# A two-layer graph convolution on one core: the last clear of four blocks of sums moved behind the last store of new rows

## The chip, the cores and the metric

One core of a Trainium2 chip runs the kernel. The metric is the device time of one execution in microseconds (us); a difference of 0.2%, 1.6 us, is about what a measurement of this kernel can tell from no change. The engines are called PE (matrix products), DVE (vector), ACT (scalar), POOL (which also issues indirect gathers) and SP (which only issues DMA transfers here).

## The reference

A graph has 3125 nodes with 128 features each and 50000 edges, sorted by their destination. Each edge has a source, a destination, one of four types and a weight. With `h = max(layernorm(x), 0)` and the weights scaled to 0..1, two layers of one form follow:

```python
def _rgcn_conv(x, src, dst, edge_type, edge_weight, W, root, bias):
    xj = x[src]
    m = jnp.zeros((xj.shape[0], W.shape[2]), dtype=x.dtype)
    for r in range(W.shape[0]):
        mask = (edge_type == r).astype(x.dtype)[:, None]
        m = m + mask * (xj @ W[r])
    m = m * edge_weight[:, None]
    out = jax.ops.segment_sum(m, dst, num_segments=x.shape[0])
    return out + x @ root + bias
...
h = jax.nn.relu(_rgcn_conv(x, src, dst, edge_type, ew, W1, root1, b1))
h = _rgcn_conv(h, src, dst, edge_type, ew, W2, root2, b2)
```

The result is the input plus the second layer's output.

## The kernel before

The order of sums is turned round: for each node and each edge type the weighted source rows are summed first, and the four sums of a node are then multiplied by the four weight matrices. The sums lie in one SBUF tensor, `sums`, 128 features on the partitions by 4 types by 3200 nodes (25 blocks of 128 nodes; `LAST` is block 24, of which only 53 nodes exist).

The edges are cut into tiles of 128 and groups of four tiles. Four groups make a lap, for the four slots of the buffer `gathered`. Each layer runs 24 laps and a remainder. For each tile the 128 source rows come from a table in HBM (`rows[0]` for layer 0, `rows[1]` for layer 1):

- mostly by an indirect gather, which POOL issues (line 414, `gather_tile`): four tiles in slot 0, three in the others. POOL fills a slot again once PE has summed the group that was in it (line 421). In some laps one or two tiles of slot 0 are fetched row by row instead, by SP (line 304, `gather_rowwise`, 32 rows ahead of each block's store) and by ACT;
- in slots 1 to 3 one tile is gathered on PE itself, as a product of one-hot matrices (DVE, line 764) with the table in SBUF (line 1040); DVE joins the two halves of the result (line 775).

PE then multiplies each tile by a matrix that ACT has built from the edges' weights (line 995) into a window of sums, and DVE adds the window to `sums` (line 740). A block whose sums are complete is multiplied by the weights (line 1095). In layer 0 ACT writes the new rows (line 565, semaphore `staged`), and SP stores each block to `rows[1]` (line 367; the last, 53 rows, at line 386; semaphore `stored`).

Every engine works down a list written out by hand, and semaphores order the engines. At the change of layers these waits matter:

- POOL starts the gathers of layer 1 only when all 25 stores of layer 0 have landed (line 438). ACT waits for the same before its second lap (line 607).
- `sums` has to be zero again for layer 1. SP clears it four blocks at a time, 1 MB in each transfer, from a zeroed buffer: behind the store of blocks 3, 7, ..., 23 (line 371, semaphore `sums_released`). ACT clears block 24. DVE waits for all six clears (line 895) after it has built the one-hot matrices of the first lap of layer 1 and ahead of its first join and its first addition to `sums`.
- SP goes on with the flag that tells whether the edges are irregular (line 387; here they are not), the wait for all stores (line 388), the branch (line 396), and the row fetches of layer 1.

The functions that the change touches, and what calls them:

Of the kernel before, what the change touches and what calls it, by code (L numbers as in the profile page):

```python
# [28 lines left out]
P = 128  # L29
# [3 lines left out]
R = 4  # L33
BLOCKS = -(-N_NODES // P)
# [25 lines left out]
CLEARED_BLOCKS = 4  # L60
# [10 lines left out]
def gnn_kernel(nc, x_rows, x_blocks, src, rowwise_src, act_row_src, dst, window_base, edge_type, edge_weight, constants,  # L71
# [11 lines left out]
    with ctx:  # L83
        def sb(name, shape, dt=fp32):
            return ctx.enter_context(nc.sbuf_tensor(name, shape, dt))
# [14 lines left out]
        sums_of = sums[:, :].rearrange("p (r n) -> p r n", r=R)  # L100
# [47 lines left out]
        zeros = sb("zeros", [P, BCOLS])  # L148
# [90 lines left out]
        def finish_sems(tag):  # L239

            return {name: sem(f"{name}_{tag}") for name in
                    ("sums_released", "rows_turned", "cols_taken", "rooted", "multiplied", "staged", "stored")}

        regular_finish = [finish_sems(f"regular{l}") for l in range(2)]
# [4 lines left out]
        def flag_value(eng):  # L249

            eng.wait_ge(flag_ready, 1)
            return eng.value_load(irregular_flag[0:1, 0:1], min_val=0, max_val=1)
# [5 lines left out]
        LAST = BLOCKS - 1  # L258
# [8 lines left out]
        def chunk_of(dram, c):  # L267
            return dram[c * PER_CHUNK * P:(c + 1) * PER_CHUNK * P, :].rearrange("(b p) f -> p b f", p=P)
# [32 lines left out]
        def fetch_row(eng, l, start, table, buffer, p, done):  # L301

            row = row_bytes[l][ds(start, ROW_BYTES)].rearrange("(o f) -> o f", o=1)
            eng.dma_start(table[p:p + 1, buffer, :].bitcast(mybir.dt.uint8), row).then_inc(done, 16)  # L304

        def row_starts(engine, index, i, p, run):
            _, loaded = nc.values_load_multi_w_load_instructions(  # L307
                index[i:i + 1, p:p + run], engines=[engine], min_val=0, max_val=(N_NODES - 1) * ROW_BYTES,
                skip_runtime_bounds_check_because="the row of a source node, an index of the gathers as well")
            return list(loaded)  # L310

        def rowwise_buffer(l, i):
            return (l * len(ROWWISE_LAPS[0]) + i) % 2
# [8 lines left out]
        def chunk_cols(c):  # L322
            return slice(c * PER_CHUNK * F, (c + 1) * PER_CHUNK * F)

        @block.sync
        def _(sp):
            sp.dma_start(src_sb[:, :], src).then_inc(src_loaded, 16)
            for c in range(CHUNKS):
                sp.dma_start(x_sb[:, chunk_cols(c)], x_blocks[:, chunk_cols(c)]).then_inc(x_loaded[c], 16)
            sp.dma_start(constants_sb[:, 0:FIRST_CONSTANTS], constants[:, 0:FIRST_CONSTANTS]).then_inc(constants_loaded, 16)  # L330
            sp.dma_start(dst_sb[:, :], dst).then_inc(edges_loaded, 16)
            sp.dma_start(type_sb[:, :], edge_type).then_inc(edges_loaded, 16)
            sp.dma_start(base_sb[:, :], window_base).then_inc(edges_loaded, 16)
            sp.dma_start(rowwise_index[:, :], rowwise_src).then_inc(rowwise_indexed, 16)
            sp.dma_start(act_row_index[:, :], act_row_src).then_inc(rowwise_indexed, 16)
            for c in range(CHUNKS):

                sp.wait_ge(rows_by_act, c + 1)
                sp.dma_start(chunk_of(rows[0], c), h_rows[0][:, chunk_cols(c)].rearrange("p (b f) -> p b f", f=F)
                             ).then_inc(rows_stored, 16)  # L340
            sp.wait_ge(raw_gathered[RAW_GROUPS - 1], 16 * GROUP)
            for l, (w, root, b) in enumerate(((W1, root1, b1), (W2, root2, b2))):
                sp.dma_start(W_sb[l][:, :], w).then_inc(params_loaded, 16)
                sp.dma_start(root_sb[l][:, :], root).then_inc(params_loaded, 16)
                sp.dma_start(b_sb[l][:, :], b.partition_broadcast(P)).then_inc(params_loaded, 16)
            sp.dma_start(constants_sb[:, FIRST_CONSTANTS:], constants[:, FIRST_CONSTANTS:]).then_inc(last_constants_loaded, 16)

            def gather_rowwise(l, first, count):
                values = []
                for row in range(first, min(first + count, P * len(ROWWISE_LAPS[l]))):  # L350
                    i, p = row // P, row % P
                    if p == 0:
                        buffer = rowwise_buffer(l, i)
                        if i >= 2:

                            sp.wait_ge(windows_summed[l], ROWWISE_LAPS[l][i - 2] * SLOTS + 1)
                        elif l == 1:
                            sp.wait_ge(windows_summed[0], ROWWISE_LAPS[0][i - 2 + len(ROWWISE_LAPS[0])] * SLOTS + 1)
                    if not values:
                        run = min(INDEX_RUN - p % INDEX_RUN, first + count - row)  # L360
                        values = row_starts(mybir.EngineType.SP, rowwise_index, i, p, run)
                    fetch_row(sp, l, values.pop(0), rowwise_rows, rowwise_buffer(l, i), p, rowwise_gathered[l][i])

            def store_block(l, fin, b):
                made, goes = (h_rows[1], rows[1]) if l == 0 else (out_sb, out_rows)
                sp.wait_ge(fin["staged"], b + 1)
                sp.dma_start(goes[ds(b * P, P), :], made[:, ds(b * F, F)]).then_inc(fin["stored"], 16)
                if fin is regular_finish[0] and (b + 1) % CLEARED_BLOCKS == 0:

                    first = b + 1 - CLEARED_BLOCKS  # L370
                    sp.dma_start(sums_of[:, :, first * P:(b + 1) * P],
                                 zeros[:, None, 0:CLEARED_BLOCKS * P].to_broadcast([P, R, CLEARED_BLOCKS * P])
                                 ).then_inc(fin["sums_released"], 16)

            def store(l, fin):
                made, goes = (h_rows[1], rows[1]) if l == 0 else (out_sb, out_rows)
                if fin is regular_finish[l]:
                    gather_rowwise(l, 0, 2 * ROWWISE_PER_LAP[l])
                    for b in range(LAST):
                        gather_rowwise(l, (b + 2) * ROWWISE_PER_LAP[l], ROWWISE_PER_LAP[l])  # L380
                        store_block(l, fin, b)
                else:
                    with sp.Fori(0, LAST) as b:
                        store_block(l, fin, b)
                sp.wait_ge(fin["staged"], BLOCKS)
                sp.dma_start(goes[LAST * P:N_NODES, :], made[0:LAST_NODES, LAST * F:]).then_inc(fin["stored"], 16)
                flag = flag_value(sp) if fin is regular_finish[l] else None
                sp.wait_ge(fin["stored"], 16 * BLOCKS)
                return flag

            sp.wait_ge(row_starts_ready, 2)
            sp.wait_ge(rows_stored, 16 * CHUNKS)
            sp.wait_ge(zeros_ready, 1)
            for l in range(2):
                flag = store(l, regular_finish[l])
                with sp.If(flag != 0):
                    store(l, again_finish[l])
# [247 lines left out]
        def _(dve):  # L645
# [78 lines left out]
            def window_cols(lap):  # L724

                windows = slice(lap * SLOTS * PER, min((lap + 1) * SLOTS, GROUPS) * PER)
                _, firsts = nc.values_load_multi_w_load_instructions(
                    base_sb[0:1, windows], engines=[mybir.EngineType.DVE], min_val=0, max_val=N_NODES - 1,
                    skip_runtime_bounds_check_because="the first edge's destination node, a row of the result")
                return list(firsts)  # L730
# [522 lines left out]
```

## Time and profile before

| | us |
|---|---|
| median of 3 runs | 806.15 (805.7 to 806.48) |
| profiled execution, its own time | 805.43 |
| its span, first to last instruction | 803.6 |
| PE busy | 723.2 (90%) |
| DVE busy | 669.4 (83%) |
| POOL busy | 593.5 (74%) |
| ACT busy | 572.3 (71%) |

The span is what the trace shows; the time of that execution is 1.83 us longer. Busy time is summed over both layers, and it does not tell which engine sets the end; the chain of work that ended last and the waits do. The granted TensorE clock was 0.993 of full speed over the span. Times in the rows are microseconds from the span's start unless marked ns.

### The profile page before, as it was taken

Reading aid. Unit: us, or ns where it says so; the run is one execution under the profiler, and the core shown is the slowest. Engines: PE = TensorE matmul, PEld = TensorE weight load, DVE = VectorE, ACT = ScalarE, POOL = GpSimd, SP = SyncE. Lnnn points to the kernel's source line nnn. Section 1 sums busy time; section 2 is a strip of 40 time slices with the busy share of each in tenths; the row PEclk is TensorE's granted clock in tenths of the full one; section 3 lists DMA queues with packets and bytes.
Section 4 is the critical chain, followed back from the end, with each engine's and each line's share of the span. In section 5 each row is a group of like instructions: output and inputs, shape, how many; then the busy total and the mean of one; then the engine's idle time right before and its main releaser. Section 6 shows DMA issues by size and latency. Waiting matters only on the chain.

```text
span 803.6 us, 21993 instructions
## 1 busy us (share of the span) xinstructions
PE 723.2 (90%) x5829; PEld 699.2 (87%) x5829; DVE 669.4 (83%) x1023; ACT 572.3 (71%) x1731; POOL 593.5 (74%) x631
## 2 busy tenths in 40 slices
PE   0489999999999989999978899899889989989997
PEld 0489899989999979999868899889889989889886
DVE  7878888988998879889368888889889888879982
ACT  7787777777877758778377677667767767758661
POOL 7777777777777777777647777777777777777774
PEclk9999999999999999999989999999999999999999
DMA  7422232232232232232222222222222222222221
GB/s 239 127 54 60 61 115 59 62 112 59 63 112 62 60 110 60 62 111 60 57 88 55 58 59 60 59 63 62 59 62 60 59 60 62 59 59 60 63 60 46
DMA packets 41292, 58.67 MB, mean 73 GB/s; under 512 B 13788, under 2 KB 27088, under 8 KB 41168
## 3 DMA queue, kind: packets, MB, share of 16 engines
q0 software_dynamic: 19968, 40.93, 19.5%
q1 hardware_dynamic: 19008, 15.60, 6.2%
q8 instruction: 47, 0.77, 0.4%
q10 hardware_dynamic: 2192, 0.73, 0.4%
q14 instruction: 77, 0.63, 0.3%
HBM read 46.08 MB, written 4.84 MB: 63 GB/s over the span
## 4 chain that ended last, share of the span: by engine, by line
POOL 42%; PE 22%; issue 18%; DVE 7%; SPq 5%; DMA 4%; ACT 1%; DVEq 0%; POOLq 0%
POOL gathered L414 42%; PE gather_ps L1040 9%; PE window_ps L995 6%; SPq L304 4%; DVE source_onehot L764 3%; DMA gathered<-rows,src_sb 3%; PE edge_ps L1040 2%; PE block_ps L1095 2%; SPq L307 1%; ACT h_rows L478 1%; PE block_ps L1075 1%; PE block_ps L1107 1%; DMA rows<-h_rows 1%; PE block_ps L1073 1%; DVE gathered L775 1%
## 5 line engine op out<-in xcount | busy, mean ns | idle before, releaser
L414 POOL DMA_INDIRECT gathered<-rows,src_sb x608 | 574.9, 946 | 196.2 <-issue 180.9
L764 DVE TENSOR_TENSOR source_onehot<-other_block_ps,constants_sb 128x1664 fp32r<-128x1664 f32 (+1 forms) x276 | 497.9, 1818 | 19.9 <-PE edge_ps L1040 13.7
L533 ACT ACTIVATE select<-constants_sb,key 128x96 f32<-128x96 f32 x766 | 224.9, 364 | 152.3 <-PE window_ps L995 132.5
L541 ACT ACTIVATE select<-select,weight,minus_weight 128x96 f32<-128x96 f32 x766 | 298.0, 457 | 30.9 <-issue 5.4
L1040 PE MATMUL gather_ps<-parts,source_onehot 128*128 128x256 f32 x2300 | 311.7, 290 | 1.1 <-DVE source_onehot L764 1.1
L1040 PEld LDWEIGHTS gather_ps<-parts,source_onehot 128*128 128x128 f32 x2300 | 286.4, 193 | 2.2 <-DVE source_onehot L764 2.2
L995 PE MATMUL window_ps<-select,gathered 128*128 128x96 f32 x1492 | 201.0, 277 | 37.1 <-DMA gathered<-rows,src_sb 30.3
L995 PEld LDWEIGHTS window_ps<-select,gathered 128*128 128x128 f32 x1492 | 185.0, 194 | 47.5 <-issue 27.4
L1040 PE MATMUL edge_ps<-parts,source_onehot 128*128 128x256 f32 x1150 | 158.0, 292 | 6.5 <-DVE parts L783 5.1
L740 DVE TENSOR_TENSOR sums<-sums,window_ps 128x96 f32 x392 | 98.4, 251 | 77.2 <-PE window_ps L995 52.0
L1040 PEld LDWEIGHTS edge_ps<-parts,source_onehot 128*128 128x128 f32 x1150 | 145.4, 195 | 11.3 <-DVE parts L783 5.6
L775 DVE TENSOR_REDUCE gathered<-gather_ps 128x128 f32<-128x256 f32 x92 | 38.6, 420 | 27.4 <-PE gather_ps L1040 26.7
L1095 PE MATMUL block_ps<-W_sb,sums 128*128 128x128 f32 x368 | 48.6, 275 | 0.0
L1095 PEld LDWEIGHTS block_ps<-W_sb,sums 128*128 128x128 f32 x368 | 44.8, 192 | 0.0
L1055 PE MATMUL other_block_ps<-constants_sb,source_cols 128*128 128x128 f32 x138 | 23.8, 282 | 0.1
L1075 PE MATMUL block_ps<-root_sb,block_cols 128*128 128x128 f32 x92 | 20.2, 300 | 0.0
L775 DVE TENSOR_REDUCE gathered<-edge_ps 128x128 f32<-128x256 f32 x46 | 19.2, 418 | 0.0
L408 POOL DMA_INDIRECT h_rows<-x_rows,src_sb x16 | 15.4, 963 | 5.0 <-issue 4.6
L995 PE MATMUL window_ps<-select,h_rows 128*128 128x96 f32 x32 | 7.4, 428 | 12.9 <-DVE select L851 7.3
L995 PEld LDWEIGHTS window_ps<-select,h_rows 128*128 128x128 f32 x32 | 7.0, 331 | 13.2 <-DVE select L851 7.4
L565 ACT ACTIVATE h_rows<-block_ps 128x128 f32<-128x128 f32 x23 | 6.3, 274 | 14.4 <-PE block_ps L1095 14.2
L1075 PEld LDWEIGHTS block_ps<-root_sb,block_cols 128*128 128x128 f32 x92 | 14.0, 190 | 2.8
(92 smaller groups left out, 216.5 us busy)
## 6 DMA issues: line engine op xcount, KB each, us to landing
rowwise_rows<-rows SPq DMA_DIRECT2D x1536, 0.5 KB
act_rows<-rows ACTq DMA_DIRECT2D x1024, 0.5 KB
gathered<-rows,src_sb POOLq DMA_INDIRECT x608, 2.6
sums<-zeros SPq DMA_DIRECT2D x6, 1024.0 KB
x_sb<-x_blocks SPq DMA_DIRECT2D x5, 320.0 KB, 5.7
rows<-h_rows SPq DMA_DIRECT2D x5, 320.0 KB, 2.7
rows<-h_rows SPq DMA_DIRECT2D x24, 64.0 KB
out_rows<-h_rows SPq DMA_DIRECT2D x24, 64.0 KB
```

The source lines that it names most:

```text
L304: eng.dma_start(table[p:p + 1, buffer, :].bitcast(mybir.dt.uint8), row).then_inc(done, 16)
L414: nc.gpsimd.indirect_dma_start(out=gathered[:, s, k, :], out_offset=None, in_=rows[l], in_offset=bass.IndirectOffsetOnAxis(ap=src_sb[:, t: ...
L533: last = nc.scalar.activation(select[:, s, k, :], numbers[:, 0:COLS], ACT.Abs, bias=key[:, ds(g * GROUP + k, 1)], scale=-1.0)
L541: last = nc.scalar.activation(select[:, s, k, :], select[:, s, k, :], ACT.Relu, bias=weight[:, ds(g * GROUP + k, 1)], scale=minus_weight[: ...
L740: nc.vector.tensor_tensor(its_sums, its_sums, window_ps[s % 2][:, j * COLS:(j + 1) * COLS] .rearrange("p (r n) -> p r n", r=R), ALU.add).t ...
L764: nc.vector.tensor_tensor(source_onehot[:, blocks, :], sources_ps[:, None, k * P:(k + 1) * P].to_broadcast([P, count, P]), node_id[:, bloc ...
L775: nc.vector.tensor_reduce(out=gathered[:, s, GROUP - 1, :], in_=gather_ps[MATMUL_SLOTS.index(s)][:, 0:PARTS * F].rearrange("p (q f) -> p f ...
L995: return nc.tensor.matmul(window_ps[s % 2][:, j * COLS:(j + 1) * COLS], gathered[:, s, k, :] if rows_of is None else rows_of, select[:, s, ...
L1040: last = nc.tensor.matmul(gather_ps[q // len(HALVES)][:, 0:PARTS * F], source_onehot[:, b, :], parts[l][:, b, :, :].rearrange("p q f -> p ...
L1055: last = nc.tensor.transpose(sources_ps[:, k * P:(k + 1) * P], source_cols[:, k:k + 1].to_broadcast([P, P]), identity[:, :])
L1075: nc.tensor.matmul(product[:, 0:F], block_cols[:, :], root_sb[l][:, :], start=(l == 1), stop=False).then_inc(fin["rooted"], 1)
L1095: last = nc.tensor.matmul(product[:, 0:F], sums_of[:, r, b * P:(b + 1) * P], W_sb[l][:, r * F:(r + 1) * F], start=False, stop=(r == R - 1))
```

## The change

The clear of blocks 20 to 23 is no longer issued by SP between the store of block 23 and that of block 24. SP now stores block 24, waits until all 25 stores have landed, and then issues this clear. The five clears before it stay where they were, and DVE still waits for all six.

```diff
+            def clear_sums(fin, b):
+
+                first = b + 1 - CLEARED_BLOCKS
+                sp.dma_start(sums_of[:, :, first * P:(b + 1) * P],
+                             zeros[:, None, 0:CLEARED_BLOCKS * P].to_broadcast([P, R, CLEARED_BLOCKS * P])
+                             ).then_inc(fin["sums_released"], 16)
+
             def store_block(l, fin, b):
                 made, goes = (h_rows[1], rows[1]) if l == 0 else (out_sb, out_rows)
                 sp.wait_ge(fin["staged"], b + 1)
                 sp.dma_start(goes[ds(b * P, P), :], made[:, ds(b * F, F)]).then_inc(fin["stored"], 16)
-                if fin is regular_finish[0] and (b + 1) % CLEARED_BLOCKS == 0:
-
-                    first = b + 1 - CLEARED_BLOCKS
-                    sp.dma_start(sums_of[:, :, first * P:(b + 1) * P],
-                                 zeros[:, None, 0:CLEARED_BLOCKS * P].to_broadcast([P, R, CLEARED_BLOCKS * P])
-                                 ).then_inc(fin["sums_released"], 16)
+                if fin is regular_finish[0] and (b + 1) % CLEARED_BLOCKS == 0 and b + 1 < LAST:
+                    clear_sums(fin, b)
...
                 sp.wait_ge(fin["staged"], BLOCKS)
                 sp.dma_start(goes[LAST * P:N_NODES, :], made[0:LAST_NODES, LAST * F:]).then_inc(fin["stored"], 16)
+                if fin is regular_finish[0]:
+
+                    sp.wait_ge(fin["stored"], 16 * BLOCKS)
+                    clear_sums(fin, LAST - 1)
                 flag = flag_value(sp) if fin is regular_finish[l] else None
                 sp.wait_ge(fin["stored"], 16 * BLOCKS)
                 return flag
```

## Rows read from the trace of the kernel before

**Rows 1.** The page, part 4: the chain that ended last, shares by engine.

```profile
POOL 42%; PE 22%; issue 18%; DVE 7%; SPq 5%; DMA 4%; ACT 1%; DVEq 0%; POOLq 0%
```

**Rows 2.** Grouped lines of POOL, 409 to 804: count, busy, mean; idle before, releasers.

```profile
L414 POOL DMA_INDIRECT gathered<-rows,src_sb x309 | 291.6, 944 | 104.9 <-issue 93.4 <-DMA rows<-h_rows 11.0 <-PE window_ps L995 0.6
```

**Rows 3.** The chain in order of time at the change of layers: start, duration, what.

```profile
403.72 0.29 ACT h_rows L565
...
404.02 5.27 DMA rows<-h_rows
...
409.56 0.94 POOL gathered L414
```

**Rows 4.** SP's queue in order of time, 386 to 412: start, duration, transfer.

```profile
403.29 0.62 SPq L371 DMA_DIRECT2D sums<-zeros  x1
404.02 0.41 SPq L386 DMA_DIRECT2D rows<-h_rows  x1
```

**Rows 5.** Stretches: length, each engine's busy time; last, clock, DMA share, GB/s.

```profile
404.40:407.40 3.00, 0.73 (x4) 0.74 (x5) 3.00 (x3) 2.55 (x9) 0.00 (x0) 0.90 0.94 342
...
407.80:408.90 1.10, 1.10 (x8) 1.10 (x7) 0.48 (x1) 1.10 (x5) 0.00 (x0) 0.50 0.07 22
408.90:409.00 0.10, 0.10 (x2) 0.10 (x2) 0.00 (x0) 0.10 (x2) 0.00 (x0) 0.50 0.04 10
...
801.10:802.40 1.30, 0.00 (x0) 0.00 (x0) 0.00 (x0) 0.00 (x0) 0.00 (x0) 1.00 0.07 20
802.40:802.50 0.10, 0.00 (x0) 0.00 (x0) 0.00 (x0) 0.00 (x0) 0.00 (x0) 1.00 0.02 5
...
294.80:295.10 0.30, 0.00 (x0) 0.00 (x0) 0.00 (x0) 0.00 (x0) 0.04 (x1) 1.00 0.05 15
```

**Rows 6.** SP's queue in order of time, 795 to the end.

```profile
800.40 0.26 SPq L386 DMA_DIRECT2D out_rows<-h_rows  x1
```

**Rows 7.** The page, part 6: issues, KB each, median us from issue to landing.

```profile
rows<-h_rows SPq DMA_DIRECT2D x5, 320.0 KB, 2.7
```

**Rows 8.** Waits of SP's queue, 386 to 430: total, times, longest.

```profile
SPq L396 <- DMA rows<-h_rows: 3.4, 1, 3.4
```

**Rows 9.** SP's queue in order of time around two clears of layer 0.

```profile
172.33 0.62 SPq L371 DMA_DIRECT2D sums<-zeros  x1
...
288.68 0.63 SPq L371 DMA_DIRECT2D sums<-zeros  x1
292.91 3.19 SPq L304 DMA_DIRECT2D rowwise_rows<-rows  x10
```

**Rows 10.** SP's queue in order of time, start of layer 1.

```profile
410.60 37.43 SPq L304 DMA_DIRECT2D rowwise_rows<-rows  x96
458.22 0.39 SPq L367 DMA_DIRECT2D out_rows<-h_rows  x1
```

**Rows 11.** DVE in order of time, 403 to 418.

```profile
415.37 0.41 DVE L775 TENSOR_REDUCE gathered<-edge_ps 128x128 f32<-128x256 f32 x1
```

**Rows 12.** POOL in order of time, beside a clear and in layer 1; idle before.

```profile
288.90 0.95 POOL L414 DMA_INDIRECT gathered<-rows,src_sb  x1 [0.30 <-issue]
290.15 0.94 POOL L414 DMA_INDIRECT gathered<-rows,src_sb  x1 [0.30 <-issue]
...
430.78 0.94 POOL L414 DMA_INDIRECT gathered<-rows,src_sb  x1 [0.30 <-issue]
```

**Rows 13.** Line 414, 409 to 804: time from a gather's issue to its landing.

```profile
DMA to landing us min/median/max: 2.5/2.5/2.7
```

**Rows 14.** The chain in order of time in layer 0, two gathers beside clears.

```profile
175.14 4.49 DMA gathered<-rows,src_sb
...
288.90 6.13 DMA gathered<-rows,src_sb
```

**Rows 15.** PE in order of time, start of layer 1; idle before and its end.

```profile
415.99 1.10 PE L995 MATMUL window_ps<-select,gathered 128*128 128x96 f32 x8 [2.46 <-DMA gathered<-rows,src_sb]
...
421.44 1.03 PE L995 MATMUL window_ps<-select,gathered 128*128 128x96 f32 x8
...
432.21 1.10 PE L995 MATMUL window_ps<-select,gathered 128*128 128x96 f32 x8 [1.23 <-DMA gathered<-rows,src_sb]
```

## The prediction

> **What bounds the kernel now.** I read the chain of work that ended last first. Over the span POOL's gathers are its largest share, 42% [rows 1]; in the second layer they are nearly all of it. The grouped POOL line of that stretch says why: 309 gathers of 944 ns, with 104.9 us of idle time, of which 93.4 is the engine's own issue gap, 0.6 waits for PE and 11.0 is one wait for a store of new rows [rows 2]. (291.6 + 93.4 + 0.6) us over 309 is 1.248 us a gather, from 409.56 to the end of the last at 795.1. So once the first gather of layer 1 has started, POOL runs at a fixed pace to 8.5 us before the end of the span. What sets the end is *when that first gather starts*.
>
> The chain across the change of layers shows that [rows 3]. ACT stages the last block of layer 0 at 403.72 + 0.29, SP issues its store at 404.02, this store takes 5.27 us to land, and POOL starts 0.26 us later, at 409.56. In that 5.27 us nothing else on the chain moves.
>
> Why 5.27? The SP queue in order of time has the clear of four blocks of sums issued at 403.29, 0.62 us long, and the last store right behind it at 404.02 [rows 4]. The stretches of DMA traffic then show two phases [rows 5]: from 404.4 to 407.4 the engines are 94% busy at 342 GB/s (3.00 us, 1.03 MB: the 1 MB clear), and from 407.8 to 408.9 the share is 0.07, about one engine of 16, at 22 GB/s. The second phase is the last store: 53 rows of 512 bytes one after the other on one engine, which begin only when the clear in front of them on the same queue is over. Its last packets fall in 408.9 to 409.0; landing at 404.02 + 5.27 = 409.29 is some 0.34 us behind.
>
> **The change, part by part.**
>
> *Taken from between the last two stores: the clear.* SP is free 0.62 us sooner, which is worth nothing at the issue: the last store waits for ACT's staged block until 404.0 either way [rows 3, 4]. What it does change is the queue: the store's packets have no megabyte ahead of them. The nearest row of a store of 53 rows with an empty queue is the last store of layer 1: issued at 800.40 [rows 6], traffic at 0.07 and 20 GB/s in 801.1 to 802.4, and one packet's worth (5 GB/s over 0.1 us) in 802.4 to 802.5 [rows 5]. So the last packet is 2.03 us behind the issue. With the same 0.34 us to landing that makes 2.37 us, and the store lands at 404.02 + 2.37 = 406.39. The 64 KB store ahead of it does not stand in the way: it is the same pair of stores.
>
> Bounds: the issue instruction lasted 0.26 us there and 0.41 us here [rows 4, 6]; if that 0.15 us is real work, landing takes 2.52 us. The five 320 KB stores of the start took 2.7 us from issue to landing [rows 7], the slow bound. The fast bound is a landing 0.2 us behind the last packet, 2.23 us. So POOL starts 2.57 to 3.04 us earlier; I take 2.90 (5.27 - 2.37), since the 800.40 store is the same transfer.
>
> *Added: SP's wait for all stores, ahead of the clear.* Behind it on SP are the clear, the flag's load, the branch, and the row fetches of layer 1. SP waited at this point before too, 3.4 us, until the same landing [rows 8], so the wait itself is not new; the order is. The clear now goes out at about 406.4, the flag's load behind it instead of under the wait. After a clear in layer 0 SP's next fetch came late: the clear issued at 288.68 for 0.63 us was followed by a fetch at 292.91, a gap of 3.6 us [rows 9]. From 406.4 + 0.63 + 3.6 the fetches start at about 410.6, as before (410.60, 1.3 us behind the landing [rows 3, 10]); if the flag's load and the branch add as much again as those 1.3 us, at 411.9. That is free: SP issues its first 96 fetches in 37.43 us and then has nothing until the store at 458.22 [rows 10], 10.2 us of cover.
>
> *Moved: the clear, 3.1 us later, beside the first gathers.* Two things wait on this transfer or share its engines.
>
> DVE waits for all clears just before it joins the first matmul-gathered tile. It does so at 415.37, and no idle time stands ahead of this instruction [rows 11]: now the wait is over long before. The work ahead of it (one-hot matrices, paced by PE's pieces) does not hang on the stores, so DVE comes to the wait at 415.4 again. The clear took its traffic from 1.1 us to about 4.5 us behind its issue [rows 4, 5]. With gathers between, the clear issued at 288.68 had its stretch of traffic over by 294.8 to 295.1 [rows 5], 6.4 us. So it lands at 406.4 + 4.8 to 6.8 = 411.2 to 413.2, and 2 to 4 us of cover are left. Cost: nothing. If that cover were gone, the join and the first window's addition would be late by the excess.
>
> The Trainium skill speaks against this part: DMA: Bandwidth & Descriptors, Rules for kernel authors, says to issue a DMA early, compute, and wait on its semaphore late. By that rule a clear issued 3.1 us later would give cover away for nothing and the sum would be 0 or a loss; the rows above show 12.1 us between its issue and the wait now, of which it needs at most 6.8.
>
> The first gathers now meet the clear. POOL's own pace does not suffer: beside the clear of 288.68 it issued gathers at 288.90 and 290.15, some 0.95 us each as ever [rows 12]. Landing does: the median is 2.5 us [rows 13], but the gather of 288.90 took 6.13 us and the one of 175.14, 2.81 us behind the clear of 172.33, took 4.49 [rows 9, 14], that is 6.4 and 7.3 us behind the clear's issue. PE's first window needs the fourth gather, issued 3.74 us behind the first. After: first gather 406.66, fourth 410.40, landed at 412.9 undisturbed, or by 406.4 + 7.3 = 413.7 behind the clear. PE waited 2.46 us for it until 415.99 [rows 15], so PE is there at 413.53: its window moves by 2.1 to 2.5 us, not by 2.9. The missing 0.4 to 0.8 us come back at PE's next wait for a gather, 1.23 us at 432.21 [rows 15]: with POOL 2.9 us ahead the gather is there for a window at 429.3, and PE, free at 430.98 before, comes by 428.9 at the latest.
>
> *Sum.* -2.90 at the first gather, 0 at POOL's pace, 0 for SP, DVE and PE: the profiled execution's 805.43 us becomes 802.5. The median of the runs is 806.15, 0.72 above that one; taken from it, 803.25. I forecast 803.2.
>
> **The rivals.**
>
> *A: as above*, 803.2; own range 802.6 to 804.2 (the bounds 2.57 to 3.04, and about 0.5 us for the spread of the medians). Chance 0.70.
>
> *B: part of it is given back.* The first windows, held behind the clear, leave PE less far ahead than POOL, and at a lap with fewer gathers, where POOL catches up with PE, it waits for a slot. POOL waits for PE twice in layer 1, 0.6 us in all [rows 2], so this is possible; against it stands PE's wait at 432.21, and later ones like it. Price: the 0.8 us by which PE is short, up to twice that: 804.0 to 804.9. Chance 0.10. In the Trainium skill, DMA: Bandwidth & Descriptors, Issuing engines are not separate DMA queues, says that transfers from any engine interleave on the same 16 DMA engines; the 6.13 us landing agrees.
>
> *C: the last store lands no sooner*, because its 5.27 us are its own and not the queue's (a slow single engine, or the table it writes). For it: one engine only, at 22 GB/s. Against it: that phase is 1.3 us of the 5.27, starts as the clear ends, and the same store took 2.03 us to its last packet at 800.40. Time 806.15. Chance 0.11.
>
> *D: slower, by DVE's wait for the clear.* It is seen if the clear lands after 415.4, 9.0 us behind its issue. It then delays the join of the first group's neighbour, PE's window of that group (done at 422.5 [rows 15]) and POOL's eighteenth gather, which needs that slot: 430.78 before [rows 12], 427.9 now. A join (0.41 us) and a window (1.1 us) must fit ahead: it costs POOL something only from a landing at 426.4, cancels the gain at 429.3, and is slower by 1.6 us from 430.9, 24.5 us behind the issue, which would make 807.8 or more. No clear in the trace took a third of that. Chance 0.05.
>
> The last 0.04 is for what I don't see, split between no change and slower.
>
> **How the numbers follow.** No change is within 0.2%, 1.6 us, of 806.15. Faster: A and 0.08 of B, 0.78. Same: C, 0.02 of B, 0.02 of the rest, 0.15. Slower: D and 0.02, 0.07. The range has A and B: 802.5 to 804.9; C, D and the rest, 0.20, are left out.
>
> **What would show it.** Right: the last store issued at about 404.0 and POOL's first gather at 406.4 to 407.0; one-engine traffic ahead of the 1 MB stretch and not behind it; the clear issued at about 406.4; PE's first window of layer 1 at 413.5 to 414; DVE's join still at about 415.4; 309 gathers in 385.6 us; the span about 800.7. Wrong: a first gather still near 409.5 (C), POOL waits for PE well above 0.6 us (B), idle time of DVE ahead of line 775 at the start of layer 1 (D).

## The result, and the profile after

| | before | after |
|---|---|---|
| median of 7 runs, us | 806.42 (805.7 to 806.76) | 803.39 (802.44 to 804.15) |
| profiled execution, its own time, us | 805.43 | 802.44 |
| its span, us | 803.6 | 800.6 |

The ratio is 0.9962, with a 95% interval from 0.9953 to 0.9971: the change takes off 2.3 to 3.8 us. The forecast was 803.2 us, in a range of 802.5 to 804.9.

Lines of `after` lie a few numbers further down: the gathers are line 421, DVE's join is 782, the last store 389, the clear 367.

The chain in order of time at the change of layers, to be read beside [rows 3]:

```profile
403.95 2.38 DMA rows<-h_rows
406.33 0.26 issue
406.58 0.94 POOL gathered L421
```

The last store is issued 0.07 us earlier than before and lands in 2.38 us instead of 5.27, so POOL starts at 406.58 instead of 409.56, 2.98 us sooner. The SP queue in order of time shows the new order, beside [rows 4, 10]:

```profile
403.95 0.26 SPq L389 DMA_DIRECT2D rows<-h_rows  x1
406.34 0.62 SPq L367 DMA_DIRECT2D sums<-zeros  x1
411.06 37.01 SPq L304 DMA_DIRECT2D rowwise_rows<-rows  x96
455.30 0.39 SPq L374 DMA_DIRECT2D out_rows<-h_rows  x1
```

SP's row fetches begin 0.46 us later than before, at 411.06, and still end at 448.07, 7.2 us ahead of the store that follows them. The stretches of traffic (DMA share and GB/s are the last two columns) are turned round, beside [rows 5]:

```profile
404.80:405.80 1.00, 0.00 (x0) 0.00 (x0) 1.00 (x1) 0.84 (x4) 0.00 (x0) 1.00 0.07 22
...
407.50:410.50 3.00, 2.56 (x21) 2.30 (x20) 2.77 (x3) 2.87 (x10) 2.08 (x4) 1.00 0.97 339
```

The one-engine phase comes first, right behind the store's issue, and the megabyte follows it, beside the first gathers. POOL's grouped line from 404 on, beside [rows 2], and its last gather:

```profile
L421 POOL DMA_INDIRECT gathered<-rows,src_sb x309 | 291.6, 944 | 102.0 <-issue 94.0 <-DMA rows<-h_rows 8.1
```

```profile
791.22 0.94 POOL L421 DMA_INDIRECT gathered<-rows,src_sb  x1 [0.30 <-issue]
```

The same 309 gathers at the same 944 ns; of the idle time only the wait for the stores has changed, 8.1 us for 11.0. The last gather starts at 791.22 and ended the list at 794.22 before: 3.00 us, all that was gained at the start of the layer. Behind it the last store is issued 5.63 us later (6.18 before) and the span ends 3.75 us behind that (3.20 before), which cancel.

### The profile page after: what moved, and what is told of

It reads as the page before. It is cut to its first block, busy times and chain, and to the rows that moved or that the text cites. A ratio compares the mean times of both kernels' runs of the same rounds, so it can differ in the third digit from the quotient of the medians.

```text
span 800.6 us, 21993 instructions
## 1 busy us (share of the span) xinstructions
PE 719.8 (90%) x5829; PEld 695.5 (87%) x5829; DVE 669.5 (84%) x1023; ACT 572.4 (71%) x1731; POOL 593.3 (74%) x631
## 4 chain that ended last, share of the span: by engine, by line
POOL 42%; PE 21%; issue 18%; DVE 7%; SPq 6%; DMA 2%; ACT 2%; ACTq 1%; DVEq 0%
POOL gathered L421 42%; PE gather_ps L1047 9%; PE window_ps L1002 6%; SPq L304 4%; DVE source_onehot L771 3%; PE edge_ps L1047 2%; PE block_ps L1102 2%; DMA gathered<-rows,src_sb 1%; SPq L307 1%; PE block_ps L1114 1%; ACT h_rows L485 1%; PE block_ps L1082 1%; PE block_ps L1080 1%; DVE gathered L782 1%; ACTq L304 1%
## 5 line engine op out<-in xcount | busy, mean ns | idle before, releaser
L1002 PE MATMUL window_ps<-select,gathered 128*128 128x96 f32 x1492 | 201.7, 278 | 36.2 <-DMA gathered<-rows,src_sb 26.5
L1047 PE MATMUL edge_ps<-parts,source_onehot 128*128 128x256 f32 x1150 | 155.4, 289 | 6.3 <-DVE parts L790 5.1
L1047 PEld LDWEIGHTS edge_ps<-parts,source_onehot 128*128 128x128 f32 x1150 | 143.1, 192 | 10.7 <-DVE parts L790 5.6
```

What stands on the lines that cost most here:

```text
L1002: return nc.tensor.matmul(window_ps[s % 2][:, j * COLS:(j + 1) * COLS], gathered[:, s, k, :] if rows_of is None else rows_of, select[:, s, ...
L1047: last = nc.tensor.matmul(gather_ps[q // len(HALVES)][:, 0:PARTS * F], source_onehot[:, b, :], parts[l][:, b, :, :].rearrange("p q f -> p ...
```

## The experiments

All kernels of a group ran on one chip beside the kernel before, whose median was 805.63 in the first group (a0, e1, e2, e4), 807.12 in the second (e3, e5, e6, e7) and 805.79 in the third (e8 to e11). So ratios are compared, not medians of different groups.

| | run | median us | ratio to before (95%) |
|---|---|---|---|
| a0 | the change again | 802.71 | 0.9965 (0.9951 to 0.9979) |
| e1 | clear behind the last store, no wait | 802.82 | 0.9974 (0.9963 to 0.9985) |
| e2 | two clears ahead of the last store | 808.77 | 1.0038 (1.0024 to 1.0052) |
| e3 | no last clear | 803.91 | 0.9961 (0.9947 to 0.9974) |
| e4 | the change, last store over 16 engines | 801.75 | 0.9954 (0.9940 to 0.9967) |
| e5 | clear from ACT's queue | 807.01 | 0.9997 (0.9988 to 1.0006) |
| e6 | clear behind 32 row fetches | 806.37 | 0.9988 (0.9979 to 0.9997) |
| e7 | clear behind 64 row fetches | 819.16 | 1.0144 (1.0128 to 1.0159) |
| e8 | e4, last result rows as 48 + 5 | 801.89 | 0.9949 (0.9931 to 0.9967) |
| e9 | order of before, last store from ACT's queue | 805.72 | 0.9997 (0.9981 to 1.0012) |
| e10 | e9, clear in four transfers | 804.36 | 0.9978 (0.9963 to 0.9994) |
| e11 | before, last store over 16 engines | 804.43 | 0.9980 (0.9965 to 0.9995) |

**a0, the change again.** 

> The changed kernel once more, beside the others of this group. The theory (call it Q: the last store's packets stand behind the clear's megabyte on SP's queue, and POOL's start sets the end) expects what was seen: first gather of layer 1 at about 406.6, about 803.4 us, 3.0 below the kernel before.

The ratio repeats, and the first gather starts at 406.96, 2.65 us behind the store's issue at 404.31: 2.38 to land, 0.26 to start.

**e1, the order without the wait.**

```diff
                 if fin is regular_finish[0]:
-                    sp.wait_ge(fin["stored"], 16 * BLOCKS)
                     clear_sums(fin, LAST - 1)
```

> The clear is issued right behind the last store, without the wait for the stores. Q: only the order on the queue matters, so the store lands 2.4 us behind its issue as in the changed kernel, first gather at 406.6, about 803.4 us; the clear's traffic then lies in about 405.4 to 408.5, ahead of most of the gathers. Rival E (engines): the store is slow because the clear is in flight at the same time, whatever their order; then its one engine still shares with the clear, it lands 4 to 5 us behind its issue, first gather at 408 to 409.3, 805 to 806 us.

The SP queue and the chain:

```profile
404.07 0.26 SPq L389 DMA_DIRECT2D rows<-h_rows  x1
404.37 0.62 SPq L367 DMA_DIRECT2D sums<-zeros  x1
```

```profile
404.07 2.37 DMA rows<-h_rows
...
406.70 0.95 POOL gathered L420
```

The clear is issued 0.30 us behind the store and is in flight while the store's rows still move; the store lands in 2.37 us all the same. The order does the work; the wait adds nothing that can be told, as the interval of e1 overlaps that of a0.

**e2, the cost doubled.**

```diff
-                if fin is regular_finish[0] and (b + 1) % CLEARED_BLOCKS == 0:
+                if fin is regular_finish[0] and (b + 1) % CLEARED_BLOCKS == 0 and b != 19:
+                    for last in ((19, 23) if b == 23 else (b,)):
...
```

> The kernel before with the suspected cost doubled: the clear of blocks 16 to 19 is taken from behind block 19's store and put between the last two stores as well, so 2 MB stand ahead of the last store. Q: another megabyte at 342 GB/s is 3.07 us, and the second issue (0.62 us) runs in its shadow: the last store lands about 8.3 us behind 404.0, first gather at about 412.6, about 809.5 us. Rival C (the store's 5.27 us are its own): first gather still at 409.6, about 806.4 us.

SP's queue and the chain:

```profile
403.94 1.31 SPq L371 DMA_DIRECT2D sums<-zeros  x2
405.29 1.19 SPq L386 DMA_DIRECT2D rows<-h_rows  x1
```

```profile
405.29 7.67 DMA rows<-h_rows
```

Two clears take SP 1.31 us to issue, so here the store's issue does move, to 405.29; POOL starts at 405.29 + 7.67 + 0.26 = 413.22, and the medians are 3.14 us apart. A second megabyte costs about what the first one did; C is out.

**e3, no last clear.**

```diff
-                if fin is regular_finish[0]:
-
-                    sp.wait_ge(fin["stored"], 16 * BLOCKS)
-                    clear_sums(fin, LAST - 1)
...
-                    dve.wait_ge(regular_finish[0]["sums_released"], 16 * clears_so_far(LAST - 1))
+                    dve.wait_ge(regular_finish[0]["sums_released"], 16 * clears_so_far(LAST - 2))
```

> The changed kernel without the last clear; blocks 20 to 23 keep layer 0's sums, and DVE waits for five clears. It shows what the clear still costs. Theory Q (the clear is wholly hidden behind the first gathers): first gather at 406.6 and about 803.4 us, as with it; PE's first window can come up to 0.5 us sooner without moving the end. Rival G (the first gathers lose to the clear and it is carried to the end): 0.5 to 1 us faster than the changed kernel, 802.4 to 802.9 us.

This run leaves out the zeroing of blocks 20 to 23, so it is a probe and no usable kernel. Its 0.9961 is that of the change itself (0.9962 and 0.9965): behind the last store the clear costs nothing that can be told, with an interval of about 1.1 us to either side. This is against rival B.

**e4, the rest of the landing.**

```diff
-        rows = [... for l, n in enumerate((NODES, N_NODES))]
+        rows = [... for l, n in enumerate((NODES, NODES))]
...
+                if l == 0:
+                    sp.dma_start(goes[LAST * P:NODES, :], made[:, LAST * F:]).then_inc(fin["stored"], 16)
```

> The changed kernel with the table of new rows padded to whole blocks, so that the last store of layer 0 moves 128 rows (64 KB, the rows behind the 53 real ones are never read) over 16 engines, not 53 rows over one. Q, and that what is left of the landing is the one-engine phase of 1.3 us: the traffic takes 0.4 to 0.6 us as for the 64 KB stores, landing about 1.6 us behind the issue, first gather at about 405.8, about 802.6 us. Rival F (what is left is the fixed time of a store): landing stays at about 2.4 us, about 803.4 us.

The chain in order of time:

```profile
403.87 1.53 DMA rows<-h_rows
...
405.67 0.94 POOL gathered L424
```

Almost two and a half times the bytes land in 1.53 us instead of 2.38: the phase on one engine is worth 0.85 us, and the median falls by 0.96 against a0 in the same group. This version is below both kernels.

**e11, that store without the move.** The wide store put into the kernel before.

> The kernel before, the clear still between the last two stores, with only the last store of layer 0 widened to 128 rows over 16 engines. Theory: the store still waits for the clear's megabyte and saves only its one-engine phase, so it lands about 4.3 us behind its issue, first gather at 408.6, 0.9 us faster, ratio 0.9989. Rival (the one-engine store, not the clear, is what costs): the whole 3 us are gained, ratio 0.9962.

The chain again:

```profile
404.08 4.18 DMA rows<-h_rows
...
408.52 0.94 POOL gathered L417
```

Landing falls from 5.27 to 4.18, and the ratio is 0.9980. So the 5.27 us are made of about 1.5 for any such store (e4), 0.85 to 1.09 for being on one engine, and 2.65 to 2.89 for the megabyte ahead.

**e5, the clear on another queue.**

```diff
                 new_block(l, fin, LAST - 1, other_block_ps)
+                if l == 0:
+                    act.wait_ge(zeros_ready, 1)
+                    act.dma_start(sums_of[:, :, (LAST - CLEARED_BLOCKS) * P:LAST * P],
+                                  ...).then_inc(fin["sums_released"], 16)
                 new_block(l, fin, LAST, turned_ps)
```

> The clear is issued from ACT's queue, at about the time at which SP issued it before (about 403.3), and SP's queue holds the stores alone. It keeps the clear in flight beside the last store but takes it off the store's queue. Theory Q in its narrow form (only the order on one queue): store lands 2.4 us behind its issue, first gather at 406.6 to 407.0 (ACT's issue may hold the last block by some 0.3 us), about 803.6 us. Rival E (shared engines, packet by packet): the store's 53 packets take turns with the clear's on that one engine, so it lands 3.5 to 4.5 us behind its issue, first gather at 407.8 to 408.8, 804.6 to 805.6 us.

The chain in order of time:

```profile
404.92 0.29 ACT h_rows L568
405.22 5.17 DMA rows<-h_rows
...
410.65 0.94 POOL gathered L417
```

Only stores stood on SP's queue here, and the last one landed as late as before. The transfers by queue (packets, MB, share of 16 engines) say how, first in 402 to 410 and then in 408 to 411. A packet is one record of traffic: 2 KB of the clear, or one row of 512 bytes of the store; the store's 54 are its 53 rows and 4 bytes more.

```profile
q10 hardware_dynamic: 528, 1.05, 35.8%
```

```profile
q10 hardware_dynamic: 76, 0.12, 11.2%
q1 hardware_dynamic: 54, 0.03, 3.7%
```

All of the store's 53 rows (q1) lie behind 408, and their trickle goes on to 410.1 at about 20 GB/s, while the clear (q10) is all but over at 408.4 (share 0.79 in the 0.4 us before, 0.12 in the 0.4 us behind). The store's first packet came at 408.37, 3.15 us behind its issue, when 508 of the clear's 512 packets of 2 KB had started. So in this run the store stood behind all but the last of the clear, though on another queue. Both rivals of this run's expectation missed, the narrow form of the prediction's own cause among them.

**e9, the other way round.** The clear on SP as before, the last store on ACT's queue.

```diff
                     act.wait_ge(fin["staged"], b + 1)
+                    if fin is regular_finish[0] and b == LAST:
+                        act.dma_start(rows[1][LAST * P:N_NODES, :], h_rows[1][0:LAST_NODES, LAST * F:]
+                                      ).then_inc(fin["stored"], 16)
```

> The order of before, the clear on SP at 403.3, but the last store issued from ACT's queue right behind its block, at about 404.1. Theory O (order of arrival at the engine, whatever the queue, as the run with the clear on ACT's queue has it): the store stands behind the whole clear again, landing about 5 us behind its issue, first gather at about 409.6, ratio 1.000. Rival Q in its narrow form (order on one queue only): landing 2.4 us, first gather 406.8, 3 us faster, ratio 0.9965. Rival E (packets take turns): landing 3.5 to 4 us, 1 to 2 us faster.

The chain in order of time:

```profile
403.78 5.55 DMA rows<-h_rows
...
409.58 0.94 POOL gathered L415
```

5.55 us, and no gain: a queue of its own did not let the store land sooner. But the packets did not simply go in the order of issue. By queue, in 406.1 to 408 and then in 408 to 409:

```profile
q1 hardware_dynamic: 202, 0.38, 58.1%
q10 hardware_dynamic: 12, 0.01, 1.1%
```

```profile
q10 hardware_dynamic: 42, 0.02, 7.0%
```

The store's first packet (q10) came at 406.13, 2.35 us behind its issue, against 0.75 us (404.70) in the changed kernel. Then 12 of its packets ran while the clear (q1) was still in flight, most of them 0.11 us apart, and the other 42 behind it, 0.023 us apart. Theory O has the landing right, and rival E the turns between the packets; neither has both.

**e10, the clear in four.** As e9; the clear of blocks 20 to 23 is four transfers, one for each type.

> As the run with the store on ACT's queue, with the last clear cut into four transfers of 256 KB (about 0.75 us of traffic each). If an engine takes turns between the queues by whole transfers: the store waits for one quarter, landing 2.8 to 3.3 us behind its issue, first gather at 407.0 to 407.5, about 2.3 us faster, ratio 0.9972. If it goes by order of arrival over all queues: behind two to three quarters, landing about 4 us, 1.2 us faster. If the store is behind all four: 0, ratio 1.000.

SP's queue around the store, and the chain:

```profile
403.73 3.04 SPq L377 DMA_DIRECT2D sums<-zeros  x4
```

```profile
404.48 3.96 DMA rows<-h_rows
```

The packets by queue in 406.2 to 407.1:

```profile
q1 hardware_dynamic: 170, 0.30, 89.0%
q10 hardware_dynamic: 34, 0.02, 6.8%
```

SP issued the four transfers at 403.73, 404.29, 404.93 and 405.58, so the store, issued at 404.48, had two of them ahead. Its first packet came at 405.70, 1.22 us behind its issue, when 137 of the clear's 512 packets had started (a quarter is 128), and its last at 408.07, when 485 had. So the store (q10) waited for about one quarter and then ran beside the others (q1), packets of the fourth among them, which was issued 1.10 us behind it. The landing of 3.96 us is the figure that the expectation had for the order of arrival (about 4), but by luck: neither that order nor turns by whole transfers (2.8 to 3.3) is what the packets show. The medians are 1.43 us apart, the interval of the ratio is 0.5 to 3.0 us.

**e6 and e7, the clear later still.** Both take it out of layer 0's list and put it among SP's row fetches of layer 1, which DVE's wait then meets.

```diff
-                    gather_rowwise(l, 0, 2 * ROWWISE_PER_LAP[l])
+                        gather_rowwise(l, 0, 32)
+                        clear_sums(regular_finish[0], LAST - 1)
+                        gather_rowwise(l, 32, 32)
```

(e7: 64 fetches first.)

> The changed kernel with the last clear later still: SP issues it behind the first 32 row fetches of layer 1, at about 420, so it lands at about 425. The cover that the prediction worked out: seen by DVE from 414 to 415.4 on, paid by POOL only from a landing at about 426.4. Theory (POOL's lead of most of a lap hides it): DVE waits some 10 us, POOL's gathers go on at 1.248 us, about 803.4 us, at most 1 more. Rival D (DVE's wait is on the path as soon as it is seen): about 10 us more, 813 us.

> The last clear behind the first 64 row fetches, at about 432, landing at about 437. Theory: POOL is held from a landing at 426.4 on, so by about 10 to 11 us less what later slack gives back: 811 to 814 us, and POOL shows one wait for PE of about that size. Rival D (paid in full from 414 on): 23 us more, about 826 us. Rival (hidden even here): 803.4 us.

DVE's first join and PE's window behind it in e6, in order of time:

```profile
425.46 0.42 DVE L784 TENSOR_REDUCE gathered<-edge_ps 128x128 f32<-128x256 f32 x1 [10.40 <-DMA sums<-zeros]
```

```profile
426.04 2.00 PE L1004 MATMUL window_ps<-select,gathered 128*128 128x96 f32 x8 [8.04 <-DVE gathered L784]
```

POOL's waits for PE from 404 on, in e6 and in e7 (total, times, longest):

```profile
POOL gathered L423 <- PE window_ps L1004: 4.1, 9, 1.7
```

```profile
POOL gathered L423 <- PE window_ps L1004: 15.6, 4, 12.8
```

In e6 the clear landed at 425.4 and DVE waited 10.40 us; POOL waited 4.1 us for PE in that execution, the slowest of its eleven, and against the change (0.9962) the ratio 0.9988 is 0.26% worse, 2.1 us. In e7 the join came at 439.08 and the ratio is 1.0144, 14.7 us above the change. So most of a 10 us wait of DVE is hidden, as the theory said, but the price begins earlier and rises faster than its landing at 426.4. One thing it left out is PE's clock: in e6 PE stood idle for 8.0 us, and the granted clock (last but two) was then 0.50, the lower of its two levels (1.2 GHz), for four microseconds and 0.69 on average over six more:

```profile
418.00:426.00 8.00, 0.00 (x0) 0.00 (x0) 0.54 (x2) 1.73 (x5) 6.14 (x7) 0.63 0.57 187
426.00:430.00 4.00, 3.42 (x15) 3.23 (x16) 2.91 (x6) 1.80 (x6) 2.84 (x3) 0.50 0.20 53
430.00:436.00 6.00, 6.00 (x38) 6.00 (x38) 4.53 (x6) 3.08 (x10) 3.65 (x4) 0.69 0.19 45
```

The eight products of PE's window took 2.00 us there and 1.10 us in [rows 15]. That the clock is what made the difference is an argument, not shown by a run.

**e8, the same at the very end.** e4, and the last 53 rows of the result stored as 48 and 5.

```diff
-                    sp.dma_start(goes[LAST * P:N_NODES, :], made[0:LAST_NODES, LAST * F:]).then_inc(fin["stored"], 16)
+                    sp.dma_start(goes[LAST * P:LAST * P + 48, :], made[0:48, LAST * F:]).then_inc(fin["stored"], 16)
+                    sp.dma_start(goes[LAST * P + 48:N_NODES, :], made[48:LAST_NODES, LAST * F:]).then_inc(last_out_stored, 16)
```

> The wide last store of layer 0 (e4) and, at the end of layer 1, the last 53 rows of the result stored as 48 rows (over 16 engines) and 5. If the one-engine phase of 1.3 us is on the path at the very end too: about 0.7 to 1.1 us below e4, 3.9 plus 0.9 = 4.8 us below the kernel before (ratio 0.994). If something else ends the execution there: as e4, ratio 0.9952.

0.9949 with an interval that holds e4's 0.9954, and medians 3.90 and 3.88 us below before: nothing gained that can be told. What does end the execution there, 3.1 to 3.8 us behind the last store's issue, these runs leave open.

## Why the prediction held, and where it did not

**What sets the end** held. POOL's gathers went on without a gap from the new start to the end; the start moved by 2.98 us and the last gather by 3.00. That the span moved by 3.0 as well has some luck in it: behind the last gather two differences of 0.55 us cancel, which the prediction did not count.

**The size** held. The landing was put at 2.37 us from the last store of layer 1, and measured 2.38; first gather 406.66 forecast, 406.58 seen; clear at 406.4, seen at 406.34; SP's fetches between 410.6 and 411.9, seen at 411.06.

**The place of the cause was too narrow.** That "the store's packets have no megabyte ahead of them" decides held (e1, e2, e11), but "in front of them on the same queue" is not what the effect hangs on: with the clear on ACT's queue (e5), or the store on it (e9), the store landed just as late. As long as the megabyte is one transfer, issuing it ahead of the store, on either queue, made the store late. The forecast came out since the change alters the order on the queue and the order of issue together. How the store is held up, the traces show in part. Its first packet came 0.75 us behind its issue with no megabyte ahead (the change and e1), 3.36 us on the clear's own queue (before), 3.15 and 2.35 us on another queue (e5, e9), and 1.22 us with the clear in four (e10). What holds that first packet back on another queue stays open.

The Trainium skill, DMA: Bandwidth & Descriptors, Queues, rings and completion order, has each DMA engine take turns between its rings packet by packet, a packet being up to 64 descriptors. The traces agree from the store's first packet on: 12 of its packets in e9, and all of them in e10, ran while the clear's were still running. In e5 that first packet came too late for it, with 508 of the clear's 512 started.

**The cover of the clear** held in its verdict, not in its numbers. e3 shows that it costs nothing. But PE's first window came at 412.87, not at 413.5 to 414, and PE waited only 0.67 us for the fourth gather, issued at 410.33: it was not held behind the clear as long as the rows of layer 0 would have allowed. PE in order of time:

```profile
412.87 1.10 PE L1002 MATMUL window_ps<-select,gathered 128*128 128x96 f32 x8 [0.67 <-DMA gathered<-rows,src_sb]
```

And "DVE comes to the wait at 415.4 again" missed: the join came at 414.05, 1.32 us sooner than in [rows 11]. DVE in order of time:

```profile
414.05 0.41 DVE L782 TENSOR_REDUCE gathered<-edge_ps 128x128 f32<-128x256 f32 x1
```

PE's 25 products ahead of it (x25, from 406.59) took 3.36 us; in the stretch 406.6 to 410 the granted clock (last but two) was 1.00 after (the upper level, 2.4 GHz) and 0.53 before (mostly the lower, 1.2 GHz), in this order:

```profile
406.60:410.00 3.40, 3.35 (x25) 3.08 (x25) 3.17 (x2) 3.27 (x11) 2.79 (x3) 1.00 0.71 243
```

```profile
406.60:410.00 3.40, 3.33 (x16) 3.34 (x17) 1.91 (x3) 3.27 (x10) 0.44 (x1) 0.53 0.27 97
```

The change itself, run again (a0), had 0.59 in that stretch, PE's first window at 413.56 and the join at 415.57, both as forecast. The 25 products took 3.36 us in e4 and e9 as well, and 4.74 to 5.70 us in before, a0, e1, e3, e8 and e11, so either occurs with either order: this belongs to the execution and not to the change. It moved no end, since POOL sets it.

**The rivals.** C fell with e2. B found nothing: POOL's line after shows no wait for PE at all. D's mechanism is real, but its point was put too late: 426.4 as the landing from which POOL pays, where e6 lost 2.1 us with a landing at 425.4, and e7 lost 14.7 at 439 where 10 to 11 were expected. The prediction counted a join and a window at full speed; that PE's slower clock after its idle time makes up the rest is likely, but not shown.

The rule of the Trainium skill weighed in the prediction (DMA: Bandwidth & Descriptors, Rules for kernel authors: issue early, wait late) holds where cover runs out: a clear 13.6 us later than the change has it cost 2.1 us (e6), 27.3 us later 14.7 (e7), while 2.0 us earlier gained nothing (e1). In the kernel before, the early clear cost the store behind it more than any cover was worth.

## What to carry to other kernels

When an engine at a fixed pace waits for a small store at a stage boundary, look at which large transfer was issued just ahead of that store, on whichever queue: 1 MB ahead of 26.5 KB cost 2.9 us here, and issuing the small one first, with or without a wait, gave it back. Then look at the store's own shape: 53 rows ran on one engine, and padding them to 128 gained another 0.9 us. Before a transfer is put off, find its waiter and count the cover, with a margin: e6 paid 2.1 us where the count gave nothing to pay.

## What the runs showed of the hardware

A transfer of 26.5 KB on another queue than a 1 MB transfer issued 1.06 us (e5) or 0.75 us (e9) ahead of it landed as late as behind it on one queue (5.17 and 5.55 us, against 5.27): its first packet came 3.15 and 2.35 us behind its issue, though from then on the packets of the two queues ran in turn (12 in e9). With the megabyte cut into four the first packet came after about one quarter, and the landing took 3.96 us. After a wait of 2.65 us by PE the granted clock was 1.00 in one execution of the changed kernel and 0.59 in another, in the same stretch of the program.
